# Expert weights cut into high and low halves by ScalarE and VectorE during four stages, in place of GpSimd

### Which function is being tuned?

```python
def _L3_ffn_ref(x, Wg, Wup, bup, Wdown, bdown):
    gate_logits = jnp.einsum('bsd,de->bse', x, Wg)
    topw, sel = jax.lax.top_k(gate_logits, K)            # K = 3, E = 12
    topw = jax.nn.softmax(topw.astype(jnp.float32), axis=-1).astype(x.dtype)
    cw = jnp.einsum('bsk,bske->bse', topw, jax.nn.one_hot(sel, E, dtype=x.dtype))
    h = jax.nn.gelu(jnp.einsum('bsd,edh->ebsh', x, Wup) + bup[:, None, None, :], approximate=False)
    y = jnp.einsum('ebsh,ehd->ebsd', h, Wdown) + bdown[:, None, None, :]
    return jnp.einsum('bse,ebsd->bsd', cw, y)
...
x = x + _L0_xattn_ref(_layernorm(x, axis=-1), ...)       # attention 0
x = x + _L0_ffn_ref(_layernorm(x, axis=-1), ...)         # experts 0
x = x + _L1_xattn_ref(_layernorm(x, axis=-1), ...)       # attention 1
x = x + _L1_ffn_ref(_layernorm(x, axis=-1), ...)         # experts 1
x = x + _L2_xattn_ref(_layernorm(x, axis=-1), ...)       # attention 2
x = x + _L2_ffn_ref(_layernorm(x, axis=-1), ...)         # multilayer perceptron
x = x + _L3_xattn_ref(_layernorm(x, axis=-1), ...)       # attention 3
x = x + _L3_ffn_ref(_layernorm(x, axis=-1), ...)         # experts 3
```

### What was edited?

ScalarE writes the high half of a piece with one scaled copy, VectorE the low half with one scalar_tensor_tensor. They do so for four pieces a batch: in attention 0 (pieces 0 to 15), in the first two batches of attention 1 (16 to 23), in attention 2 (24 to 39) and in the multilayer perceptron (40 to 55). The loads bring two pieces each, 28 in all, and two are in flight. The filling of the row tables, until now behind all loads, is issued just ahead of load 14. GpSimd's spreading of the keys for attentions 2 and 3 moves into experts 1, a batch at a time. The diff, with most context left out:

```diff
@@ -53,8 +53,11 @@
 PIECES = W_COLS // PIECE
+LOADS = PIECES // 2
 PIECES_L0 = -(-W_1 // PIECE)
 PIECES_L1 = -(-W_UP // PIECE)
+CUTS = {0: 0, 2: 6}
+CUT_SINGLE, CUT_MLP = 4, 10
 
@@ -142,10 +145,8 @@
         raws = sb("raws", [P, 2, PIECE])
-        raw = [raws[:, i, :] for i in range(2)]
         scaleds = sb("scaleds", [P, 2, PIECE])
-        scaled = [scaleds[:, i, :] for i in range(2)]
-        scale64 = sb("scale64", [P, 1])
+        raw = [raws, scaleds]
         WHL = sb("WHL", [P, W_COLS // P, 2, P], F16)
@@ -268,7 +269,7 @@
         ld_w = [sem(f"ld_w{i}") for i in range(2)]
-        w = sems("w", "raw_used")
+        w = sems("w", "high", "raw_used")
         pre = sems("pre", "spread", "bias", "kT_mm", "kT", "v_mm", "v", "const", "kbd", "vbd",
@@ -359,23 +360,25 @@
             sp.dma_start(wr[:, :], router).then_inc(ld["small"], 16)
-            for n in range(PIECES):
+            for n in range(LOADS):
                 if n >= 2:
-                    sp.wait_ge(w["raw_used"], n - 1)
-                if n == PIECES_L0:
+                    sp.wait_ge(w["raw_used"], 2 * n - 2)
+                if n == PIECES_L0 // 2:
                     sp.dma_start(mw[:, :, :], mlp_w).then_inc(ld["later"], 16)
...
                     sp.dma_start(m2[:, :, :], mask2).then_inc(ld["later"], 16)
-                    sp.wait_ge(pre["const"], 9)
+                    sp.wait_ge(pre["const"], 8)
                     sp.dma_start(bd[0:E3, :], bdown).then_inc(ld["later"], 16)
                     sp.dma_start(bd[LO_DOWN:LO_DOWN + E3, :], bdown).then_inc(ld["later"], 16)
-                sp.dma_start(raw[n % 2], moe_w[:, n * PIECE:(n + 1) * PIECE]).then_inc(ld_w[n % 2], 16)
-            sp.wait_ge(pre["const"], 10)
-            for h in range(HALVES):
-                flat = xs_d[h].rearrange("(r p) d -> p r d", p=P)
-                sp.dma_start(flat[:, :, 0:2 * P], bcast(zeros[:, :], 1, FILLS)).then_inc(ld["zero"], 16)
-                sp.dma_start(flat[:, :, 2 * P:ROW], spare[:, :].bitcast(F16).rearrange("p (r d) -> p r d", d=2))\
-                    .then_inc(ld["zero"], 16)
+                if n == PIECES_L1 // 2 + 2:
+                    sp.wait_ge(pre["const"], 9)
+                    for h in range(HALVES):
+                        flat = xs_d[h].rearrange("(r p) d -> p r d", p=P)
+                        sp.dma_start(flat[:, :, 0:2 * P], bcast(zeros[:, :], 1, FILLS)).then_inc(ld["zero"], 16)
+                        sp.dma_start(flat[:, :, 2 * P:ROW], spare[:, :].bitcast(F16).rearrange("p (r d) -> p r d", d=2))\
+                            .then_inc(ld["zero"], 16)
+                sp.dma_start(raw[n % 2][:, :, :], moe_w[:, 2 * n * PIECE:2 * (n + 1) * PIECE]
+                             .rearrange("p (a b) -> p a b", a=2)).then_inc(ld_w[n % 2], 16)
 
@@ -451,42 +454,23 @@
             nc.gpsimd.memset(before[:, 0, :], 0.0).then_inc(pre["const"], 1)
-            nc.gpsimd.memset(scale64[:, :], WSCALE).then_inc(pre["const"], 1)
             nc.gpsimd.memset(zeros[:, :], 0.0).then_inc(pre["const"], 1)
...
             nc.gpsimd.iota(spare[:, :], [[P, FILLS]], base=PLANES, channel_multiplier=1).then_inc(pre["const"], 1)
-            pool.wait_ge(pre["const"], 10)
-
-            def keys_apart(l):
-                pool.wait_ge(pre["kT"], l + 1)
-                for b in range(BATCHES):
-                    ins = nc.gpsimd.tensor_tensor(kbd[l][:, b, :, :], bcast(kT[:, l, b, :], 1, HEADS),
-                                                  bcast(headm, 2, KEYS), ALU.mult)
-                ins.then_inc(pre["kbd"], 1)
-
-            keys_apart(0)
-            keys_apart(3)
-
-            def cut(n, at):
-                here = bass.ds((2 * at + n) * (PIECE // P), PIECE // P)
-                factor = scale64[:, :].to_broadcast([P, PIECE])
-
-                def parts(a):
-                    return a.rearrange("p (c n) -> p c n", n=P)
-
-                pool.wait_ge(ld_w[n], 16 * (at + 1))
-                nc.gpsimd.tensor_tensor(scaled[n], raw[n], factor, ALU.mult)
-                nc.gpsimd.tensor_tensor(WHL[:, here, 0, :], parts(raw[n]), parts(factor), ALU.mult)
-                pool.drain()
-                nc.gpsimd.tensor_tensor(WHL[:, here, 1, :], parts(scaled[n]), WHL[:, here, 0, :], ALU.subtract)\
-                    .then_inc(w["raw_used"], 1)
-
-            with pool.Fori(0, PIECES // 2) as i:
-                cut(0, i)
-                cut(1, i)
+            pool.wait_ge(pre["const"], 9)
+
+            def keys_apart(l, b):
+                at = bass.ds(b, 1)
+                nc.gpsimd.tensor_tensor(kbd[l][:, at, :, :], bcast(kT[:, l, at, :], 2, HEADS),
+                                        bcast(bcast(headm, 1, 1), 3, KEYS), ALU.mult).then_inc(pre["kbd"], 1)
+
+            pool.wait_ge(pre["kT"], 1)
+            for b in range(BATCHES):
+                keys_apart(0, b)
+
+            pool.wait_ge(pre["kT"], 4)
             pool.wait_ge(A[0]["x"], BATCHES)
-            keys_apart(2)
 
@@ -496,6 +480,8 @@
                                                 ALU.subtract).then_inc(s["split"], 1)
+                    if e in (3, 6):
+                        keys_apart(2 if e == 3 else 3, b)
 
@@ -567,6 +553,15 @@
 
+            def high(first, b, i):
+
+                at = 4 * (b + first) + i
+                if i % 2 == 0:
+                    act.wait_ge(ld_w[i // 2], 16 * (b + first + 1))
+                A_(WHL[:, bass.ds(at * (PIECE // P), PIECE // P), 0, :],
+                   raw[i // 2][:, i % 2, :].rearrange("p (c n) -> p c n", n=P), ACT.Copy, scale=WSCALE)\
+                    .then_inc(w["high"], 1)
+
             def query(stage, b):
@@ -593,14 +588,23 @@
                     after = following(f"a{l}", b, left > 0)
+
+                    def cut(i):
+                        if l in CUTS:
+                            high(CUTS[l], b, i)
+
                     copy(b, 0)
...
                     ex(b, 2)
+                    cut(0)
                     turned(*after)
+                    cut(1)
                     ex(b, 3)
                     query(*after)
+                    cut(2)
                     copy(b, 2)
                     copy(b, 3)
+                    cut(3)
                     if left:
@@ -631,10 +635,18 @@
                     A_(s1a[:, :, :], s1b[:, :, :], ACT.Exp).then_inc(s["exped"], 1)
+                    if left > 1:
+                        high(CUT_SINGLE, b, 0)
                     turned(*after)
+                    if left > 1:
+                        high(CUT_SINGLE, b, 1)
                     act.wait_ge(s["pT_mm"], b + 1)
                     A_(p1T[:, :], pb[1][0:KEYS, :], ACT.Copy).then_inc(s["pT"], 1)
+                    if left > 1:
+                        high(CUT_SINGLE, b, 2)
                     query(*after)
+                    if left > 1:
+                        high(CUT_SINGLE, b, 3)
                     if not left:
@@ -785,6 +797,7 @@
                         affine(b, t)
+                        high(CUT_MLP, b, t)
                     if left > 1:
@@ -879,7 +892,7 @@
                         if first:
-                            pe.wait_ge(pre["kbd"], {0: 1, 3: 2, 2: 3}[l])
+                            pe.wait_ge(pre["kbd"], BATCHES if l == 0 else 3 * BATCHES)
                     if t >= 2:
@@ -1386,6 +1399,14 @@
 
+            def low(first, b, i):
+
+                at = 4 * (b + first) + i
+                here = bass.ds(at * (PIECE // P), PIECE // P)
+                dve.wait_ge(w["high"], at + 1)
+                stt(WHL[:, here, 1, :], raw[i // 2][:, i % 2, :].rearrange("p (c n) -> p c n", n=P), WSCALE,
+                    WHL[:, here, 0, :], ALU.mult, ALU.subtract).then_inc(w["raw_used"], 1)
+
             def norm_free(stage, b):
@@ -1433,17 +1454,25 @@
 
+                    def cut(i):
+                        if l in CUTS:
+                            low(CUTS[l], b, i)
+
                     softmax(b, 2, lambda: ln(0))
                     ln(1)
+                    cut(0)
                     softmax(b, 3, lambda: ln(2))
                     ln(3)
+                    cut(1)
                     norm(b, 0, lambda: ln(4))
...
                     ln(7, 8, 9, 10)
+                    cut(2)
                     if left:
...
                         ln(12)
+                        cut(3)
                         norm(b, 2, lambda: ln(13))
@@ -1514,14 +1544,21 @@
                     ln(*range(7))
+                    if left > 1:
+                        low(CUT_SINGLE, b, 0)
+                        low(CUT_SINGLE, b, 1)
                     dve.wait_ge(s["exped"], b + 1)
...
                     ln(*range(9, 15))
+                    if left > 1:
+                        low(CUT_SINGLE, b, 2)
                     if left:
...
                     ln(15, 16)
+                    if left > 1:
+                        low(CUT_SINGLE, b, 3)
                     if not left:
@@ -2069,12 +2106,14 @@
 
```

(9 more changed lines are left out.)

### Where does the old version spend its time?

One profiled execution on the slowest core, in us unless ns is written; L12 is line 12 of the kernel. 1 busy time (PEld: TensorE's weight loads), 2 busy tenths in 40 slices (PEclk: granted clock), 3 DMA queues, 4 the chain that ended last, 5 costly groups with the idle time before them and its releaser, 6 DMA issues.

```text
span 874.3 us, 16093 instructions
## 1 busy us (share of the span) xinstructions
PE 665.2 (76%) x4781; PEld 427.4 (49%) x4781; DVE 674.2 (77%) x2214; ACT 342.6 (39%) x594; POOL 361.0 (41%) x392
## 2 busy tenths in 40 slices
PE   4298764658789888888879977998981198969990
PEld 3165531223455545555446623546661077757870
DVE  6989899999878797979987746857885078836694
ACT  1143232112234646464434422546440166636550
POOL 2979998970005454444410000000006435776551
PEclk9688777789669999999979955969995599979996
DMA  4232222289999970000000000000002233232414
GB/s 144 59 87 72 73 63 73 64 146 156 59 98 157 75 1 0 0 0 1 1 1 0 1 0 1 0 1 1 0 28 84 64 97 100 62 101 81 131 48 123
DMA packets 97469, 49.28 MB, mean 56 GB/s; under 512 B 34571, under 2 KB 94883, under 8 KB 97412
## 3 DMA queue, kind: packets, MB, share of 16 engines
q1 hardware_dynamic: 93636, 40.81, 32.2%
q0 software_dynamic: 3776, 7.77, 2.7%
HBM read 22.33 MB, written 23.07 MB: 52 GB/s over the span
## 4 chain that ended last, share of the span: by engine, by line
PE 32%; issue 28%; POOL 19%; POOLq 8%; DVE 7%; ACT 3%; DMA 2%; SPq 1%; DVEq 0%; ACTq 0%
POOLq L481 7%; POOL hl L497 7%; POOL WHL L480 5%; POOL xs_d L510 4%; PE pb L1247 3%; PE pb L1187 3%; PE pb L885 3%; PE pb L904 2%; POOL WHL L482 2%; PE pb L1170 2%; PE pb L1265 2%; PE pb L895 2%; PE pb L815 2%; PE pb L816 2%; PE pb L817 2%
## 5 line engine op out<-in xcount | busy, mean ns | idle before, releaser
L497 POOL TENSOR_TENSOR hl<-big,hh 128x512 f16<-128x512 f32 x72 | 83.4, 1179 | 165.6 <-ACT hh L694 165.6
L815 PE MATMUL pb<-WHL,hh 128*128 128x128 f16 (+2 forms) x352 | 80.6, 262 | 34.9 <-POOL hl L497 20.5
L518 POOL DMA_INDIRECT yp_d<-kbd,dest x70 | 70.8, 1012 | 65.8 <-DVE kbd L1987 57.6
L1978 DVE TENSOR_TENSOR hl<-big,hl 128x512 f16<-128x512 f32 x70 | 48.7, 696 | 52.3 <-ACT hl L738 51.0
L816 PE MATMUL pb<-WHL,hl 128*128 128x128 f16 (+2 forms) x352 | 79.8, 260 | 0.0
L817 PE MATMUL pb<-WHL,hh 128*128 128x128 f16 (+2 forms) x352 | 79.3, 259 | 0.0
L815 PE MATMUL pb<-xhl,WHL 128*128 (+1 forms) x152 | 60.3, 397 | 20.2 <-DVE xhl L1544 17.6
L694 ACT ACTIVATE hh<-big 128x512 f16<-128x512 f32 x72 | 44.3, 630 | 58.6 <-DVE big L1919 58.6
L524 POOL IOTA xhl<- 128x3 int32 x4 | 0.4, 126 | 159.4 <-DVE X L2070 159.4
L815 PEld LDWEIGHTS pb<-WHL,hh 128*128 128x128 f16 x352 | 35.5, 101 | 61.4 <-issue 19.4
L482 POOL TENSOR_TENSOR WHL<-scaleds,WHL 128x384 f32 x56 | 55.1, 985 | 13.1 <-issue 13.1
(11 more groups left out here) (275 smaller groups left out, 1902.0 us busy)
## 6 DMA issues: line engine op xcount, KB each, us to landing
xs_d<-zeros SPq DMA_DIRECT2D x2, 6912.0 KB, 64.5
raws<-moe_w SPq DMA_DIRECT2D x56, 192.0 KB, 2.4
hh<-xs_d SPq DMA_DIRECT2D x70, 64.5 KB
xhl<-big SPq DMA_DIRECT2D x6, 256.0 KB
att<-big SPq DMA_DIRECT2D x6, 256.0 KB
kbd<-yp_d SPq DMA_DIRECT2D x6, 256.0 KB, 3.6
big<-yp_d SPq DMA_DIRECT2D x6, 256.0 KB
yp_d<-kbd,dest POOLq DMA_INDIRECT x70
```

What stands on the lines that cost most here:

```text
L497: nc.gpsimd.tensor_tensor(hl[:, j, at + c, :], big[:, j, at + c, :], hh[:, j, at + c, :], ALU.subtract).then_inc(s["split"], 1)
L518: pool.indirect_dma_start(yp_d[h], bass.IndirectOffsetOnAxis(ap=dest3[:, n, j % GROUP:j % GROUP + 1], axis=0), y_out[:, n % STORES, j % GR ...
L815: mm(dst, sh, mh, start=start, stop=False)
L1978: tt(h_lo[i % 2], h_full[i % 2], h_hi[i % 2], ALU.subtract).then_inc(s["split"], 1)
```

### What were the times without the change?

| | |
|---|---|
| time, median of 3 | 878.08 us (873.93 to 880.64) |
| profiled execution | 876.1 us, span 874.3 us |
| granted TensorE clock, mean | 0.852 |
| busy: TensorE, VectorE, ScalarE, GpSimd | 665.2, 674.2, 342.6, 361.0 us |
| VectorE adds batches 2 and 3 of attention 0 (L1465) | at 58.01 and 77.01 us, so 19.0 us a batch |
| the same in attention 2 | at 480.23 and 494.33 us, so 14.1 us a batch |
| last piece of weights loaded, first filling issued | 182.3 us |
| stages by their last additions to X | attention 1 to 262 us, experts 1 to 455, attention 2 to about 545, perceptron to 601, attention 3 to 656 |

### What did the forecast say?

The prediction took SyncE's in-order transfers, with the fills ahead of load 14, to decide the time. From 878 us, minus 39 of relief, plus 20 of added work and 120 of stall, it came to 979 us, range 955 to 1000.

### What happened to the run time?

The edit cost 8.6% of the run time.

The kernel after the change takes 952.85 us (median of 4, 949.4 to 954.43) against 876.93 us before (873.93 to 880.64): ratio 1.0858, 95% interval 1.0802 to 1.0914. It is 8.6% slower. The profiled execution has a span of 951.6 us and a mean clock of 0.821.

The account below looks back on a forecast made before the run.

Parts of the forecast that it names:

- The relief of VectorE: Attention 0 and experts 0: short layer norm operations no longer held up by GpSimd's cutting, some 36 us less, 3 at start.
- The stall: Attention 2: load 14 waits behind the fills in SyncE's order, stalling every engine for about 120 us.
- The added work: Cutting on ScalarE and VectorE: attention 0 8 us, attention 1 3, attention 2 5, perceptron 4; together about 20.
- The other side: Load 14 isn't held back by the fills, no stall, kernel ends at 859 us; faster by over 1% given 0.05.

### Why was the prediction right in its cause and wrong in its size?

**The cause was right.** The prediction said that the fills, moved ahead of load 14 on SyncE's queue, would hold that load back and stall every engine. They did: the main cause of the measured 8.6% is that the 13.8 MB of fills were put ahead of a load of weights in SyncE's queue. Their issue began at 413.5 us, when 26 pieces were cut, and held SyncE for 93 us; the next load, which ScalarE wanted at 425.5 us, was there at 535.4 us, and for 109.9 us the engines had next to no work (TensorE was busy for 1.7 us of them). Of this wait, 81 us had passed before SyncE even issued the load, at 506.7 us; the other 29 went by while it was issued and moved behind the fills. With the fills issued one wait earlier and nothing else changed, the kernel took 839.98 us, 3.9% less than before the change. With the fills left where they were and the loads on GpSimd's queue it took 847.03 us, so the cause is that the load stood behind the fills in one queue, and not that the DMA engines were full with them.

**The time was 26 us too high** (979 forecast, 952.85 measured, below the range from 955). The forecast of +101 us is 23.7 above the +77.3 of the traces, and the sum can be gone through term by term. The first two terms below made it some 30 us too high, the others some 6 too low:

- The relief of VectorE while GpSimd no longer cuts is the term that was mis-sized most. The prediction took 36 us off for the layer norm's short operations (20 in attention 0, 16 in experts 0) and 3 at the start, and put 8 on for cutting 16 pieces, so attention 0 and experts 0 were to be 31 us shorter; they are 49.5 us shorter (21.9 and 27.6). The step that failed is the pricing by the layer norm alone. In experts 0 that price was right: summed over the stage (count times mean of each group) the layer norm's operations take 16.3 us less. But rows are routed there too, in about ten kinds of short operations on SBUF that GpSimd had held up as well, and together the operations other than the layer norm's take 14 us less: from 119 to 209 us the running count of 128x8 took 398 ns on average before, and takes 154 ns now, and the 128x32 product that writes the experts' weights 784 and 187 ns. VectorE's busy time in experts 0 fell from 101.8 to 72.7 us. In attention 0 the layer norm itself was priced too low: its operations take 27.2 us less, while the 16 low halves cost VectorE 8.9 us (8 forecast). With GpSimd made to do its old operations on unused data, those two stages were 55.8 us longer again.
- The stall was forecast at 120 us and cost attention 2 108.4 us (174.5 against 66.1 without it). That ScalarE would want the load 12 to 13 us after the fills began was right (12.0). The fills took less long: 121.9 us from their first issue to the load, for which 133 had been read off the trace before, where they ran beside work.
- The added work was sized well: attention 1 is 3.3 us longer (3 forecast), attention 2 5.2 without the stall (5), the perceptron 3.5 (4).
- Two small terms were missing. Experts 1 are 3.0 us longer since GpSimd spreads keys there (8 operations, 8.6 us busy). TensorE waits no longer than before for GpSimd's subtractions (20.6 and 20.5 us), but longer for the layer norm (7.0 us after, 4.6 before): one of its 128x4 operations on VectorE takes 541 ns on average where it took 361, and the other groups of VectorE in the stage take the same to within 0.1 us. In the batch looked at, that operation ran from 232.03 to 232.85 us, beside the spreading from 231.78 to 232.83. So it is the same holding up of VectorE, in small; it was not tested by a run. The last two stages are 3.3 us longer in the changed kernel and not in the one without the stall (55.7 and 218.0 us). Why is not settled.

**The other side,** that the load isn't held back by the fills and the kernel ends at 859 us, did not come true. Its sum is that of the change without the stall, and with the fills issued earlier the kernel took 840 us, as the relief of attention 0 and experts 0 was larger than forecast there too.

### What carries over to other kernels?

A queue of transfers is a program with an order of its own: before something large is moved ahead in it, ask which transfer stands behind it and when that one is wanted. A large transfer without urgency belongs in a stretch in which its queue has nothing due, or on another queue; here that was worth 109 us, where all the rest of the change gained some 34 us. When VectorE bounds a stage and GpSimd works beside it, compare VectorE's short operations with the same ones where GpSimd rests, and count all of them, not only one kind.

### What did the runs show of the hardware?

- Issuing the same four fills held SyncE for 93.2 us where the other engines stood waiting for most of that time (413.5 to 506.7 us), for 109.0 us in the kernel before and 108.7 us in the kernel with the fills moved forward, both beside work, and for 116.9 us beside work and loads on another queue. In the kernel before, the DMA engines moved 163 GB/s at a share of 1.21 from 200 to 210 us, and 3 GB/s at a share of 1.88 from 230 to 240 us (the share counts the time that packets took, so overlapping ones can bring it over 1). In the stall they moved 3 GB/s at 1.90 both from 455 to 465 and from 515 to 525 us. That fits the two fills of 54 KB, which are written in 27,648 elements of 4 bytes (from 180 to 320 us in the kernel before, 27,744 packets of under 512 B went): 54 KB at 3 GB/s is 18 us by estimate, so the two small ones took about 37 of the 121.9 us from the first fill to the load.
- TensorE's granted clock was 0.54 on average, near its lower level of 1.2 GHz, from 422 to 532 us, while the engine stood in the stall (5.2 us busy in 110), and 0.84 on average over the 46 us behind it.
